# A graph attention layer on one core: running sums kept in PSUM, the first tile gathered ahead, and POOL joining logits and mask

### What does this kernel compute?

```python
qkv = x @ qkv_w + qkv_b                     # q, k: 4 x 8; v: 4 x 16
qe = q[s] * scale + (edge_attr @ q_rpe_w + q_rpe_b)
ke = k[t] + (edge_attr @ k_rpe_w + k_rpe_b)
ve = v[t] + (edge_attr @ v_rpe_w + v_rpe_b)
compat = einsum('ehd,ehd->eh', qe, ke)
ex = exp(compat - segment_max(compat, s)[s])
attn = ex / (segment_sum(ex, s)[s] + 1e-16)
out = segment_sum(ve * attn, s)
y = layernorm(x + out)
```

### What does the change do?

- `scale` and `residual` read `acc` from PSUM: `acc[i]` is now row 4 of `ps_sum[i]`, which PE's sums don't use, and no longer an SBUF tensor.
- `on_pool` becomes max(4, (3s - 68) // 4): four slots fewer for POOL and four more for DVE (fewer where the floor of 4 holds): 1027 slots on POOL in all instead of 1415.
- POOL makes `known` = partial logits - mask in SBUF (`edge_part`), two tiles ahead, between its product and its sends. PE adds it with one matmul instead of two. `minus_ident` goes. `gather_rec` no longer waits for PE.
- The tiles run in the order `RANK_OF`: the three smallest (26, 27, 27 slots) first, then 67, 58, ... to 28.
- The row buffers `qx_ring` and the first tile's record buffer `rec_0` lie in the memory of `qx`, which is kept over both stages. POOL issues the six first row gathers in the sort's block after its last scatter, then waits for the scatters, then gathers the first tile's records.
- Sends go in turn, one an iteration up to tile position 83 and up to two from 84 on. The last groups are of 7, 7, 6, 4, 2 and 2 tiles, the loop ends after NB + 6 steps instead of NB + 10, and the table of Exp isn't loaded again after the last groups; the table of Sqrt is loaded after the last exponential.
- The denominator's 1e-16 is added after the copy for POOL instead of before it. PSUM is opened with a bf16 matmul of `iota_row`. Seven small steps of DVE move into the overflow branch. ACT loads its table ahead.

```diff
+AHEAD = RB + 2
+RANK_OF = [NB - 1, NB - 2, NB - 3, *range(NB - 3)]
@@ gnn_kernel
+        T["qx"] = kept("qx", [P, NB, QX])
+        T["qx_ring"] = [T["qx"][:, k, :] for k in range(QB)]
...
@@ sort_stage, send_loop
-            for j in range(NU):
-                pool.wait_ge(scattered[j], 16 * CT * (NCH // NU))
@@ sort_stage, gpsimd
             both_ways(pool, send_loop)
+            pool.wait_ge(qx_out, 16)
+            pool.wait_ge(order_steps, RANKED)
+            for b in range(AHEAD):
+                pool.indirect_dma_start(T["qx_ring"][b], None, qx_dram[:, :],
+                                        bass.IndirectOffsetOnAxis(node_i[:, RANK_OF[b]:RANK_OF[b] + 1], 0)).then_inc(T["qx_in"][b], 16)
+            for j in range(NU):
+                pool.wait_ge(scattered[j], 16 * CT * (NCH // NU))
+            pool.wait_ge(T["qx_in"][0], 16)
+            pool.indirect_dma_start(T["rec_0"][:, 0:SLOTS[RANK_OF[0]], :].rearrange("p s f -> p (s f)"), None, rec_dram[:, :],
+                                    bass.IndirectOffsetOnAxis(T["qx_ring"][0][:, QX - 1:QX].bitcast(I32), 0)).then_inc(T["rec_in_0"], 16)
@@ attend_stage
-        on_pool = [max(4, (3 * s - 52) // 4) for s in SLOTS]
+        on_pool = [max(4, (3 * s - 68) // 4) for s in slots]
-        acc = [sb(f"acc{i}", [P, DIM]) for i in range(2)]
+        acc = [t[:, SUM, :] for t in ps_sum]
-        marks = [*range(0, NB - 14, 14), NB - 14, NB - 6, NB - 2, NB]
+        marks = [*range(0, NB - 28, 14), NB - 28, NB - 21, NB - 14, NB - 8, NB - 4, NB - 2, NB]
-        last_step = NB + 10
+        last_step = NB + 6
+        for b in range(last_step):
+            for _ in range(1 if b < NB - 14 else 2 if b < NB else NB):
+                if ready < NB and groups[group_of[ready]][1] + 3 <= b:
+                    ready_at[b].append(ready)
+                    ready += 1
@@ attend_stage, gpsimd
                     if b >= RB:
                         pool.wait_ge(dve_spent, b - RB + 1)
                         pool.wait_ge(pool_spent, b - RB + 1)
-                        pool.wait_ge(with_known, b - RB + 1)
...
+            def edge_part(b):
+                if b < NB:
+                    i, s = b % 2, slots[b]
+                    if b >= 2:
+                        pool.wait_ge(with_known, b - 1)
+                    pool.wait_ge(rec_in[b % RB], 16 * (b // RB) + 16)
+                    pool.wait_ge(past_made, b + 1)
+                    pool.tensor_tensor(known[i][:, :, 0:s].rearrange("p h s -> p s h"), rec[b % RB][:, 0:s, 0:H],
+                                       past[i][:, 0:s].unsqueeze(2).broadcast_to((P, s, H)), ALU.subtract).then_inc(known_made, 1)
...
                     products_of_values(pool, rec[b % RB], prob_s[i][:, :, 0:k], msg[i], s - k, s).then_inc(pool_spent, 1)
-                for t in ready_at(b - 1):
+                    edge_part(b + 2)
+                for t in ready_at[b - 1]:
                     send(t)
@@ attend_stage, tensor
-                pe.wait_ge(rec_in[b % RB], 16 * (b // RB) + 16)
-                pe.wait_ge(past_made, b + 1)
+                pe.wait_ge(known_made, b + 1)
                 pe.wait_ge(dotted_all, b + 1)
-                nc.tensor.matmul(lg, ident[:, :], rec[b % RB][:, 0:s, 0:H].rearrange("p s h -> p h s"), start=False, stop=True,
-                                 skip_group_check=True)
-                nc.tensor.matmul(lg, minus_ident[:, :], past[i][:, 0:s].unsqueeze(1).broadcast_to((P, H, s)), start=False,
-                                 stop=True, skip_group_check=True).then_inc(with_known, 1)
+                nc.tensor.matmul(ps_lg[i][:, :, 1:s + 1], ident[:, :], known[i][:, :, 0:s], start=False, stop=True,
+                                 skip_group_check=True).then_inc(with_known, 1)
@@ attend_stage, vector
-                dve.tensor_tensor(y[:, b % YB, :], acc[b % 2][:, :], qx[b % QB][:, DH:DH + DIM], ALU.add).then_inc(added, 1)
+                dve.tensor_tensor(y[:, b % YB, :], acc[b % 2], qx[b % QB][:, DH:DH + DIM], ALU.add).then_inc(added, 1)
@@ attend_stage, scalar
-                act.activation(den[b % RB][:, :], den[b % RB][:, :], ACT.Identity, bias=tiny[:, 0:1]).then_inc(den_safe, 1)
                 if b >= 2:
                     act.wait_ge(pool_spent, b - 1)
                 act.activation(prob_s[i][:, :, 0:k], ps_prob[i][:, :, s - k:s], ACT.Copy).then_inc(prob_copied, 1)
+                act.activation(den[b % RB][:, :], den[b % RB][:, :], ACT.Identity, bias=tiny[:, 0:1]).then_inc(den_safe, 1)
```

More of the change, by code:

```diff
@@ L110, in gnn_kernel @@
         )
+        T["qx"] = kept("qx", [P, NB, QX])
+        T["qx_ring"] = [T["qx"][:, k, :] for k in range(QB)]
+        first = max(SLOTS[t] for t in RANK_OF[::RB])
+        T["rec_0"] = T["qx"][:, QB:NB, :].rearrange("p b f -> p (b f)")[:, 0:first * ROW].rearrange("p (s f) -> p s f", f=ROW)
+        T["qx_in"] = [keep.enter_context(nc.semaphore(f"qx_in{k}")) for k in range(QB)]
+        T["rec_in_0"] = keep.enter_context(nc.semaphore("rec_in0"))
         digits = keep.enter_context(ExitStack())
@@ L1033, in group_at, with overflow @@
         def group_at(b):
-            for g, (_, b1) in enumerate(groups):
-                if b == b1 + 1:
-                    return g
-            return None
-        def ready_at(b):
-            found = []
-            for b0, b1 in groups:
-                late = b - (b1 + 3)
-                if b1 < NB - 2 and 0 <= late < b1 - b0:
-                    found.append(b0 + late)
-                elif b1 >= NB - 2 and late == 0:
-                    found.extend(range(b0, b1))
-            return found
+            return next((g for g, (_, b1) in enumerate(groups) if b == b1 + 1), None)
+        ready_at = {b: [] for b in range(-1, last_step)}
+        ready = 0
+        for b in range(last_step):
[3 more added lines that the diff above has]
+                    ready += 1
+        assert ready == NB
         def by_head(t):
             return t.rearrange("p (h d) -> p h d", h=H)
-        def overflow(eng, loop):
+        def overflow(eng, loop, after=None, before=None):
             m = eng.value_load(crowded[0:1, 0:1], min_val=0, max_val=1)
             with eng.If(m > 0):
+                if before:
+                    before()
                 passes = eng.alloc_register(f"passes_{loop.__name__}")
@@ L1058, in overflow @@
                     loop(b, passes)
+                if after:
+                    after()
         def every_pass(eng, b, passes, one):
@@ L1090, in pool_overflow, with pool_after @@
                 pool.wait_ge(c_out, 16 * b + 16)
+            def pool_after():
+                pool.indirect_dma_start(rec_0[:, 0:slots[0], :].rearrange("p s f -> p (s f)"), None, rec_dram[:, :],
+                                        bass.IndirectOffsetOnAxis(qx[0][:, QX - 1:QX].bitcast(I32), 0)).then_inc(c_out, 16)
+                pool.wait_ge(c_out, 16 * NB + 16)
             def gather_node(b):
@@ L1112, in send @@
                 pool.wait_ge(normed, b + 1)
-                pool.indirect_dma_start(out[:, :], bass.IndirectOffsetOnAxis(node_i[0:rows, b:b + 1], 0),
+                pool.indirect_dma_start(out[:, :], bass.IndirectOffsetOnAxis(node_i[0:rows, RANK_OF[b]:RANK_OF[b] + 1], 0),
                                         y[0:rows, b % YB, :], None).then_inc(y_out[y_part(b)], 16)
-            overflow(pool, pool_overflow)
-            for b in range(ahead):
-                gather_node(b)
-                if b >= ahead - RB:
-                    gather_rec(b - (ahead - RB))
+            overflow(pool, pool_overflow, pool_after)
+            for b in range(1, RB):
+                gather_rec(b)
+            edge_part(0)
+            edge_part(1)
             for b in range(last_step):
                 if b < NB:
-                    i, s, k = b % 2, SLOTS[b], on_pool[b]
+                    i, s, k = b % 2, slots[b], on_pool[b]
                     pool.wait_ge(prob_copied, b + 1)
@@ L1316, in _ @@
                 if b < NB:
-                    i, s, own = b % 2, SLOTS[b], SLOTS[b] - on_pool[b]
+                    i, s, own = b % 2, slots[b], slots[b] - on_pool[b]
                     half = own // 2
@@ L1404, in _ @@
                     softmax(b + 1)
-                for t in ready_at(b):
+                    if b + 1 == NB - 1:
+                        act.activation(warmed[:, :], tiny[:, 0:1], ACT.Sqrt)
+                for t in ready_at[b]:
                     normalise(t)
```

97 lines of the change are left out of this document (50 added, 47 removed).

### Where does the old version spend its time?

The page is one execution under the profiler, slowest core; times in us unless marked ns, Lnnn a source line. Parts: engine busy times, 40 slices in busy tenths (PEclk is TensorE's granted clock), DMA queues, the critical chain, the costliest instruction groups (busy, mean ns, idle before and its releaser), DMA issues. The chain is left out here.

```text
span 5309.5 us, 104472 instructions
## 1 busy us (share of the span) xinstructions
PE 4238.7 (80%) x21888; PEld 3750.4 (71%) x21888; DVE 4436.5 (84%) x18397; ACT 3197.7 (60%) x7799; POOL 3604.1 (68%) x3680
## 2 busy tenths in 40 slices
PE   5658988888888888888888888888888887487875
PEld 4547877777777777777777777777777776366665
DVE  8998988888888888888888888888888886699896
ACT  6986766666666666666666666666666665134444
POOL 0006777777777777777777777777777777556665
PEclk8995555555555555555555555555555555799898
DMA  3104444444444444444444444444444446677774
GB/s 87 31 0 137 144 128 129 129 128 129 129 129 130 128 130 129 128 129 128 129 129 130 129 129 129 129 128 129 128 128 128 129 129 146 236 291 284 288 277 166
DMA packets 377939, 756.10 MB, mean 142 GB/s; under 512 B 142015, under 2 KB 205830, under 8 KB 364984
## 3 DMA queue, kind: packets, MB, share of 16 engines
q1 hardware_dynamic: 254050, 381.31, 25.7%
q0 software_dynamic: 123808, 373.89, 19.7%
HBM read 567.24 MB, written 187.60 MB: 142 GB/s over the span
## 5 line engine op out<-in xcount | busy, mean ns | idle before, releaser
L620 POOL DMA_INDIRECT rec_dram<-recs,place_i x3232 | 3125.3, 967 | 1011.4 <-issue 972.0
L770 PE MATMUL ps_feat<-w_in,edge_in 51*128 51x128 f32 x6464 | 1655.4, 435 | 627.0 <-ACT recs L781 626.6
L770 PEld LDWEIGHTS ps_feat<-w_in,edge_in 51*128 51x128 f32 x6464 | 1436.9, 325 | 802.4 <-issue 712.4
L753 PE MATMUL ps_look<-free_rec,lo_hotT 128*128 128x98 f32 x6464 | 1608.8, 431 | 0.9 <-ACT lo_hotT L794 0.9
L656 DVE SCALAR_TENSOR_TENSOR matches<-ids_b,src_f,ps_const 128x128 bf16<-128x128 int16 (+3 forms) x3232 | 1570.7, 542 | 0.0
L753 PEld LDWEIGHTS ps_look<-free_rec,lo_hotT 128*128 128x128 f32 x6464 | 1472.3, 332 | 1.1 <-ACT lo_hotT L794 1.1
L781 ACT ACTIVATE recs<-ps_feat 128x512 f32<-128x512 f32 x808 | 481.3, 596 | 1482.1 <-DMA rec_dram<-recs,place_i 1478.9
L676 DVE TENSOR_TENSOR place_i<-first,rank 128x4 int32<-128x4 f32 x808 | 132.1, 164 | 709.6 <-ACT recs L781 708.9
L665 DVE CUSTOM_DVE_ANT_0 picked<-hi_hot,ps_look 128x98 f32<-128x98 bf16 x3232 | 631.0, 252 | 0.6 <-PE ps_look L753 0.6
L788 ACT ACTIVATE lo_hotT<-ids_b,minus_p 128x512 f32<-128x512 int16 x808 | 575.1, 712 | 4.3 <-DMA w_in<-kv_dram 4.3
L794 ACT ACTIVATE lo_hotT<-lo_hotT,one 128x512 f32<-128x512 f32 x808 | 570.2, 706 | 0.0
(11 more groups left out here) (170 smaller groups left out, 3583.0 us busy)
## 6 DMA issues: line engine op xcount, KB each, us to landing
ids_b<-id_dram SPq DMA_DIRECT2D x808, 384.0 KB
rec_dram<-recs,place_i POOLq DMA_INDIRECT x3232
edge_in<-in_attr SPq DMA_DIRECT2D x808, 36.0 KB
w_in<-kv_dram SPq DMA_DIRECT2D x808, 12.0 KB
qx_dram<-qx SPq DMA_DIRECT2D x1, 4753.0 KB, 43.9
kv_dram<-dig_i SPq DMA_DIRECT2D x14, 336.0 KB, 2.6
xt<-in_xT SPq DMA_DIRECT2D x14, 224.0 KB, 3.3
qx_t<-qx_dram,node_i POOLq DMA_INDIRECT x98
```

The costliest lines, as they stand in the source:

```text
L620: pool.indirect_dma_start(rec_dram[:, :], bass.IndirectOffsetOnAxis(place_i[j][:, m:m + 1], 0), recs[j][:, m, 0:ROW], None).then_inc(scatt ...
L753: last = nc.tensor.matmul(ps_look[j % NS][:, m, 0:NB], lo_hotT[j % NS][:, P * m:P * (m + 1)], free_rec[j % 2][:, :], start=True, stop=True)
L770: last = nc.tensor.matmul(ps_feat[j % 2][:, m, :], edge_in[j][0:K_ROWS, tile], w_in[j][0:K_ROWS, :], start=True, stop=True)
```

### How long did it take before?

| | us |
|---|---|
| median of 3 runs | 5313.2 (5312.39 to 5313.63) |
| the profiled execution | 5311.24 |
| its span, first to last instruction | 5309.5 |
| POOL's last scatter of the sort, issued | 4540.7 |
| first `dot` of the attend stage | 4569.1 |
| last `dot` | 5266.55 |

### Did it help?

Faster: a run takes 2.9% less time than it did.

The changed kernel takes **5159.3 us** (median of four runs, 5156.3 to 5161.2); the kernel before took 5312.8 us beside it. The ratio is 0.971, with an interval of 0.9694 to 0.9728: 2.9% faster, 153 us. Forecast were 5168 us, 2.7% faster, in a range of 5130 to 5245. The profiled execution took 5161.2 us, its span 5159.5.

The account below looks back on a forecast made before the run. A ring of DVE and POOL, with DVE stalled 120 us by POOL's product, was taken as the bound. 4572.5 + 565 (537 plus extras) + 23.1 + 3.7 = 5164, rounded up to 5168 us; range 5130 to 5245.

Parts of the forecast that it names:

- Sums in PSUM: DVE's scaling and residual add: with one SBUF input each, the 120 us of stall go.
- Slots and joining: Per tile: four slots fewer, POOL -0.48 us, DVE +0.27; joining adds POOL 0.44 plus 0.05, DVE's 0.29 wait for PE goes.
- POOL's queue: POOL's joining two tiles ahead waits for that tile's records; costed at nothing, with 1.6 us of cover.
- Denominator: Adding it after the copy of the probabilities starts both products 0.2 us earlier; nothing by itself.
- Head: New tile order and early gathers: attend block 2 us later, first dot near 4558, 67-slot dot at 4572.5 us.
- Tail: Sends in turn and smaller last groups: last dot to end of span 23.1 us instead of 42.9.
- The sum: Tiles from the 67-slot one on, each at its slower engine: 93, 368 and 76 us, together 537.
- The extras: Added to the tiles' sum: roots of nine groups 15 us, PE's low clock and gather scatter 8, joining 5.
- The stall that stays: Rival: PSUM operands are held up too, so only head and end win, 5276 us; chance 0.04.
- POOL's new wait: Rival: POOL's wait for records before issuing gathers sets a 7.75 us period, 5328 us, slower; chance 0.05.
- Everything overlaps: Rival: no group stalls and joining at its low end, 5132 us; chance 0.11.
- DMA bound: Rival: steady transfers reach at most 360 GB/s, 5193 us; chance 0.2, together with a joining of 0.9 us.

Follow-up runs that it names:

- psum_alone: The kernel before with one edit alone, acc moved into ps_sum's bank in PSUM: 5190.3 us, ratio 0.977.
- fewer_bytes: The changed kernel with DVE's reciprocal of the root at the step's end and, from the ninth tile, three quarters of the records gathered: 5139.5 us, ratio 0.967.
- sums_read_from_psum_once: The changed kernel with the sum first written to SBUF and scaled from there into PSUM; the residual add reads PSUM: 5194.0 us, ratio 0.977.
- first_gathers_undone: The changed kernel with rows and records of the first tiles gathered in the attend block again, in the new tile order: 5159.9 us, ratio 0.971.
- root_later_one_less_on_pool: The changed kernel with DVE's reciprocal of the root at the step's end and on_pool using 72 instead of 68: 5150.5 us, ratio 0.969.

### Why was the prediction right, step by step?

1. **Sums in PSUM.** Said: 120 us of stall go, by two operands in SBUF. Shown alone: 122 us, and undone: 104. Held, in mechanism and size.
2. **and 3. Slots and joining.** The joining was put at 0.44 + 0.05 us at 148 elements and took 0.46; 0.49 at 164. Its low and high ends (0.16 and 1.8) were wide of it. DVE's wait for PE was worth 0.29 to 0.36 us a tile. What the prediction did not say is that neither part would help without the other. It also gave PE no say while its clock stays; behind most roots the clock fell, and DVE waited 11.8 us for PE.
4. **POOL's queue.** Costed at nothing. By the groups of lines POOL stood 10.8 us in all ahead of the joining for want of a record, 11 times in 98 tiles; the cover held for the others.
5. **Denominator.** No run took it apart; left open.
6. **Head.** This step failed. I took the attend block to begin 2 us later because the six row gathers lay beside the wait for the scatters. The row gathers took POOL 7.6 us as said, but behind them the wait for the scatters took no time any more, and the block begins 7 to 10 us after POOL's last issue whatever that is. The block came 8.4 us later, the first dot at 4562.8 instead of 4558, the 67-slot dot at 4579.6 instead of 4572.5: 7 us short.
7. **Tail.** 27.7 us and not 23.1. The term mis-sized is a root with two table loads that I left out: that of tiles 90 to 93, of 0 to 97, falls behind the last dot (DVE waits 3.29 us), and PE comes to the last sums late and needs 7.95 us for two tiles, where one took 3.29 just before: its granted clock is 0.56 from 5141 to 5143 us.

**The sum.** Positions 3 to 16 were put at 93 us and took 93.3 (4579.55 to 4672.80). Positions 17 to 83 were put at 368 and took 383.5, six roots among them. From there to the last dot they were put at 76 and took 75.5. So 537 us before the extras, against 552.3 with them. The extras (roots 15, clock and scatter 8, joining 5) came to 15 instead of 28. A root costs more than 1.7 us: 2.5 at the first and 3.6 to 4.8 at those after it with the step behind it counted, which is TensorE's low clock and stood in the sum as a term of its own, 8 us together with the scatter. But DVE's own tile is cheaper than I had it, 5.75 us against 5.90 at 41 slots and 5.47 against 5.55 at 37. 7 + 5 us too little at both ends and 13 too much in between: that the total lies within 0.2% is in part these two errors against each other, and so luck. The 9 us that are left between 5168 and 5159.3 are mostly two others: 4 us of rounding up, and the 3.7 us added to the span, where the median of this kernel lies 0.2 us below the span of its profile.

**The rivals.** The stall that stays fell with *psum_alone*; POOL's new wait fell with the changed kernel's own period, 5.85 us where it asked for 7.75. *Everything overlaps* fell with the roots, which stall DVE 27.5 us in all. *DMA bound* at 360 GB/s fell too: the changed kernel runs at 384 GB/s for 100 us. So the Trainium skill's 358 GB/s (SBUF — State Buffer, "A bandwidth-pool intuition that's wrong (but worth ruling out)") is no limit for this core alone. But the engines are 0.97 busy at that rate, and *fewer_bytes* shows that with the root awaited later the bytes do cost 11 us: the rival had a resource that counts, and too low a rate. The half-as-much-again for reads with a long step (GPSIMD Engine Reference, "7. Performance pitfalls for Q7 kernels", which the prediction took from the Trainium skill) did not show: 148 elements took 0.46 us and 164 took 0.49, 1.9 ns an element as in POOL's product. It was not put to the test either, since the joining reads four neighbouring elements of 4 bytes and only then steps on to the next record, while the page speaks of the inner step.

### What carries over to other kernels?

If a short DVE instruction with both inputs in SBUF takes as long as POOL's instruction beside it, put one of its inputs in PSUM; and when you move an instruction on DVE, look again at what POOL does at its new place. When two engines and the DMA stand within a few per cent of each other, an edit that shifts work from one to the other can bring nothing alone: change both sides, and price it by the engine that waits after the change. A wait that costs 27 us can lend another engine the same time: taking it away gave 9 us, and a quarter fewer bytes 11 more. Look at TensorE's granted clock behind every stall: behind a pause of 2.1 us the sums took a third longer here, though not behind every pause of that length.

### What did the runs show of the hardware?

- A DVE instruction with two SBUF inputs is held up for the whole of POOL's elementwise product or joining: one of 0.14 to 0.22 us lasts until POOL is through, up to 4.47 us in the rows above. With one input in PSUM it runs in 0.21 to 0.22 us at any place. Of the adds and scalings that met POOL's work, 13 of 18, 74 of 75 and 7 of 7 with two SBUF inputs lasted over 0.5 us, and 0 of 31 and 0 of 85 with one in PSUM. POOL's DMA issues hold nothing up: in *sums_read_from_psum_once* 45 scalings begin beside one and before another and take 0.21 to 0.24 us. This agrees with the Trainium skill, SBUF — State Buffer, "SBUF: two separate sides", which calls the pair of ports that GpSimd and DVE share an exclusive lock held for a whole instruction. It gives the lock to the one that starts first; in 8 of the 13 the scaling is stamped 0.22 to 0.66 us ahead of the product and is held up all the same, so the stamps alone don't say who wins. POOL held up by DVE was not looked for.
- TensorE's granted clock falls to 0.50, the lower level, behind pauses: after 2.12 us of idle time behind a root the 20 matmuls of a tile's sums took 6.13 us instead of 4.55; 22 took 7.78 instead of 4.80 in *first_gathers_undone*. It did not fall behind the first root of the changed kernel, where PE had stood idle for 2.43 us.
- POOL's instruction of 4-element runs costs no more per element than its product: 0.39 us for 112 elements, 0.46 for 148, 0.49 for 164, 1.9 ns for each further one.
- The attend block begins 7.1 us (*first_gathers_undone*), 8.6 (changed kernel) or 9.6 (kernel before) after the end of POOL's last DMA issue in the sort's block, with no engine at work in between. None of the runs shows what that time is.
- One core alone moved 384 GB/s over 100 us and 393 in *root_later_one_less_on_pool*, with the DMA engines 0.97 to 0.99 busy.
